# A gated recurrence with an FP4 feed-forward gate: queries kept unnormalised, and the prologue and the first two chunks put in another order

## The chip, the cores and the metric

One NeuronCore of a Trainium2 chip runs the whole kernel. The time is device microseconds of one execution, median of several. TensorE (PE) multiplies matrices into PSUM, VectorE (DVE), ScalarE (ACT) and GpSimd (POOL) work elementwise and reduce, SyncE (SP) issues most DMAs. Each engine runs its own instructions strictly in order; semaphores join them.

## The reference

```python
xn = layernorm(x)                                   # x: (16, 256, 128), no affine
# attention-like part: ctrl = xn @ W_ctrl + b_ctrl, cut into 9 parts
q, k, v = heads(dwconv_silu(q_in)), heads(dwconv_silu(k_in)), heads(dwconv_silu(v_in))   # 16 heads of 8
q = q * rsqrt(sum(q * q) + 1e-12)                   # per head
k = k * rsqrt(sum(k * k) + 1e-12)
def step(vec, S):                                   # 256 steps, one after the other
    vp   = vec.reshape(b, 64, 2) @ W_block          # 2x2 blocks
    rot  = rotate(vp, ang)                          # by cos and sin of the angle
    vec  = sigmoid(ug) * rot + (1 - sigmoid(ug)) * silu(cand)
    delta = v - einsum(S, k)
    S    = sigmoid(a) * S + sigmoid(be) * outer(k, delta)
    read = einsum(S, q)
m     = rmsnorm(reads, eps=1e-6) * rms_m            # per head of 8
vread = rmsnorm(vecs) * rms_v
s = (concat([m, vread]) @ W_out + b_out) * sigmoid(og)
# feed-forward part: inputs and weights of each product are rounded to FP4 in blocks of 16
g = silu(fp4_linear(silu(fp4_linear(xn, w_gate)) * fp4_linear(xn, w_up), w_down))
out = x + s * g
```

## The kernel before

The 256 steps are cut into 8 chunks of 32 (`CT`); a chunk holds all 16 batches, so 512 tokens. Inside a chunk two steps are taken at once: 16 *pair steps* (`NM`). The recurrence runs on VectorE with partitions = (batch, pair of heads): per pair step the products of state and keys (`MP`), their sums, the two deltas, the outer products (`D_B`) and the update of `S`; between them the two steps of the vector recurrence (`VP`). All this is a chain, and `pair_step` writes it out in order. Behind the delta of a pair step m a hook, `fill(ch, m)`, puts one other VectorE task: gate products of the feed-forward part (`h_mul`), scales (`x_scale`, `h_scale`), reciprocals (`inv_norms`), the dots that prepare the next chunk (`pair_dots`), reductions of the reads.

While VectorE runs chunk c, the other engines prepare chunks c+1 and c+2 and finish chunk c-1. Their order is written by hand in `before()` (the prologue) and `body(ch, c)`, once per engine; bodies 0, 1 and 2 have an order of their own, bodies 3 to 6 share one, 7 is the last. In the names, `nxt`, `nxt2`, `nxt3` are the chunks 1, 2 and 3 ahead, `prv` the one behind.

The preparation of a chunk: layer norm (`ln_...`), transpose on PE, ScalarE copies the transposed input to `XC` and `XNT` (`copy_xnt`), then PE's products in turn: queries, keys and values with the convolution folded into four taps (`project` with `w_tap`), the angle, the candidate, the gates, alpha and beta (`w_all`), all through two PSUM banks `PJ0`, `PJ1`, each read out by ScalarE (`evac_...`) before its next use. Queries and keys go through HBM scratch to change their layout: `store_qk`, `load_qk` into `LB`; the rotated rest goes the same way (`store_rest`, `z_scratch`, `load_rest`). In the new layout ScalarE squares queries and keys (`SQ`), PE sums the squares per head (`sumsq`), ScalarE takes the root into `sr`, VectorE the reciprocal, and GpSimd scales queries and keys (`prepb_norm`), multiplies their pairs, and after VectorE's sums (`pair_dots`) applies alpha and beta (`prepb_pair`). VectorE's chunk opens when those are done (`prepb`) and copies the keys to PSUM (`load_keys`). Chunk 0 does this in halves: keys in the prologue on VectorE (`prep_keys`), queries later on GpSimd (`prep_queries`). In chunk 0 the vector recurrence starts 6 pair steps late (`LAGS`), when the rest of chunk 0 has been loaded.

After a chunk GpSimd multiplies the stored states with the queries (`reads_odd`, `reads_even`, L649), VectorE sums (L1459), ScalarE squares, PE sums, ScalarE takes the root (`reads_sqrt`), VectorE the reciprocal, GpSimd scales. The feed-forward part of chunk c runs in between: `transpose_xq`, `gate_up` on PE, `silu_gate`, `h_mul`, the FP4 rounding (`h_scaled`, `h_offset`, `h_round`), `down` on PE with `copy_ht` on ScalarE between its transposes and its products.

## Time and profile before

| | |
|---|---|
| three runs | 504.37, 505.00, 505.22 us, median 505.0 |
| profiled execution | 503.71 us, its span 501.9 us |
| VectorE busy | 449.1 us (89%) |
| PE / POOL / ACT busy | 369.0 / 367.1 / 270.5 us |

Read the chunks from the instructions that copy the keys for pair steps 0 to 7 (`K_B<-KK`, L1564): VectorE opens chunks 0 to 4 at 37.18, 93.82, 152.29, 211.48 and 270.33. So chunks 0 to 3 take 56.6, 58.5, 59.2 and 58.9 us, the next three 52.9, 52.6 and 52.7. In a row of a timeline the number in brackets at the end is the idle time of the engine just before, with what ended it.

### The profile page before, as it was taken

The numbers are of one execution on the slowest core, as the hardware profiler recorded it, in microseconds if no ns is written. First come the engines' busy times: TensorE is split into PE (matmuls) and PEld (weight loads), VectorE is DVE, ScalarE is ACT, GpSimd is POOL, SyncE is SP. The second block draws the span as 40 slices with busy tenths as digits, with TensorE's granted clock in tenths as the row PEclk, the third lists the DMA queues.
The fourth block names the chain that finished last, engine by engine and source line by source line (L and its number), as shares of the span: only waits on it lengthen the run. The fifth ranks groups of instructions, "written<-read, shape, count | busy, mean of one in ns | idle before, by whom it ended". The sixth has DMA issues, their size and how long they took to land.

```text
span 501.9 us, 6116 instructions
## 1 busy us (share of the span) xinstructions
PE 369.0 (74%) x1329; PEld 221.0 (44%) x1329; DVE 449.1 (89%) x1695; ACT 270.5 (54%) x549; POOL 367.1 (73%) x295
## 2 busy tenths in 40 slices
PE   6758897685587788787876997698876476485636
PEld 2234444342263354553453646363644263273535
DVE  6769699699987899859999999999999999999984
ACT  4566785776369538862676359634634324133222
POOL 3642345978595989799598977997699859832962
PEclk9957999799989899798957897889759555575575
DMA  4222745420934057357604841293208210301233
GB/s 127 40 42 71 145 85 135 96 54 1 206 73 89 0 118 177 48 131 153 124 3 100 185 104 23 64 200 89 37 25 185 54 21 7 99 1 22 64 84 84
DMA packets 158250, 42.20 MB, mean 84 GB/s; under 512 B 141379, under 2 KB 156163, under 8 KB 158214
## 3 DMA queue, kind: packets, MB, share of 16 engines
q1 hardware_dynamic: 156390, 41.36, 38.6%
q10 hardware_dynamic: 1824, 0.46, 0.4%
q8 instruction: 11, 0.18, 0.1%
q14 instruction: 25, 0.20, 0.1%
HBM read 22.40 MB, written 19.14 MB: 83 GB/s over the span
## 4 chain that ended last, share of the span: by engine, by line
DVE 43%; PE 19%; POOL 13%; ACT 13%; issue 6%; DMA 3%; SPq 1%; ACTq 1%; POOLq 0%; DVEq 0%
DVE R L1459 6%; DVE S L1623 5%; DVE MP L1598 5%; POOL PQ L649 5%; DVE D_B L1605 4%; DVE D_B L1613 4%; DVE VP L1542 4%; PE PJ L1914 3%; DVE D_B L1549 3%; PE PJ L1926 3%; DVE S L1634 2%; PE GATE_B L1950 2%; DVE HID L1418 2%; DVE D_B L1391 2%; PE O_B L2022 1%
## 5 line engine op out<-in xcount | busy, mean ns | idle before, releaser
L1914 PE MATMUL PJ<-XC,w_tap 128*128 128x512 f32 x192 | 94.1, 634 | 4.3 <-ACT XC L954 3.8
L649 POOL TENSOR_TENSOR PQ<-S,Q 128x2048 f32<-128x2048 f32 (+4 forms) x25 | 73.7, 2977 | 3.5 <-DVE S L1634 3.5
L1542 DVE TENSOR_TENSOR VP<-LB,D_B 128x48 f32<-128x48 f32 x256 | 58.0, 227 | 4.6 <-DMA LB<-z_scratch 4.6
L1914 PEld LDWEIGHTS PJ<-XC,w_tap 128*128 128x128 f32 x192 | 38.6, 204 | 50.7 <-issue 47.5
L1623 DVE SCALAR_TENSOR_TENSOR S<-S,GA,D_B 128x64 f32<-128x64 f32 x256 | 59.4, 273 | 0.3
L1598 DVE TENSOR_TENSOR MP<-S,K_B 128x256 f32<-128x256 f32 x128 | 53.6, 419 | 3.7
L1613 DVE TENSOR_TENSOR D_B<-K_B,DT 128x256 f32<-128x256 f32 x128 | 54.1, 423 | 1.2
L1605 DVE TENSOR_REDUCE D_B<-MP 128x32 f32<-128x256 f32 x128 | 53.5, 418 | 0.3
L1992 PE MATMUL UP_B<-w_gu,XQT 128*128 128x352 f32 x64 | 30.9, 570 | 29.0 <-DVE HID L1418 26.1
L1549 DVE TENSOR_REDUCE D_B<-VP 128x16 f32<-128x48 f32 x256 | 51.5, 201 | 0.1
L1459 DVE TENSOR_REDUCE R<-PQ 128x256 f32<-128x2048 f32 (+5 forms) x18 | 38.8, 2155 | 6.2 <-POOL PQ L649 4.7
L603 POOL TENSOR_TENSOR HID<-HID,h_s 128x1408 f32<-128x1408 f32 x8 | 20.7, 2588 | 26.1 <-DVE h_s L1397 26.1
L1987 PE MATMUL GATE_B<-w_gu,XQT 128*128 128x352 f32 x64 | 28.4, 529 | 13.8 <-ACT SG L1077 6.6
L1917 PE MATMUL PJ<-XC,w_all 128*128 128x512 f32 (+1 forms) x64 | 34.4, 638 | 3.9 <-ACT ZV L976 2.6
L1634 DVE TENSOR_TENSOR S<-S,D_B 128x128 f32<-128x128 f32 x128 | 36.4, 285 | 0.3
L1926 PE MATMUL PJ<-YA,w_rot 128*128 128x512 f32 x32 | 22.4, 839 | 18.9 <-ACT RET L1012 18.8
L609 POOL TENSOR_TENSOR HID<-HM,HID 128x1408 f32<-128x1408 f32 x8 | 25.3, 3164 | 14.3 <-ACT HM L935 14.3
L1077 ACT ACTIVATE SG<-GATE_B 128x352 f32<-128x352 f32 x32 | 14.7, 460 | 38.3 <-PE UP_B L1992 38.2
L2022 PE MATMUL O_B<-w_dn,HQT 128*128 128x128 f32 (+1 forms) x192 | 33.7, 327 | 0.0
L2010 PE MATMUL T_B<-ident,HID 128*128 128x128 f32 (+1 forms) x96 | 20.8, 336 | 17.1 <-ACT HQT L1085 12.9
L1992 PEld LDWEIGHTS UP_B<-w_gu,XQT 128*128 128x128 f32 x64 | 12.9, 221 | 42.4 <-DVE HID L1418 34.5
L2022 PEld LDWEIGHTS O_B<-w_dn,HQT 128*128 128x128 f32 (+1 forms) x192 | 30.8, 239 | 1.0 <-ACT HQT L1085 0.9
(253 smaller groups left out, 962.0 us busy)
## 6 DMA issues: line engine op xcount, KB each, us to landing
z_scratch<-ZR SPq DMA_DIRECT2D x8, 768.0 KB, 4.6
LB<-z_scratch SPq DMA_DIRECT2D x8, 768.0 KB, 6.5
OC<-reads_scratch SPq DMA_DIRECT2D x16, 256.0 KB, 3.3
qk_scratch<-ZQ SPq DMA_DIRECT2D x7, 512.0 KB, 3.8
LB<-qk_scratch SPq DMA_DIRECT2D x7, 512.0 KB, 4.4
v_scratch<-ZV SPq DMA_DIRECT2D x8, 256.0 KB, 3.3
LB<-v_scratch SPq DMA_DIRECT2D x8, 256.0 KB, 3.7
reads_scratch<-VH SPq DMA_DIRECT2D x8, 256.0 KB, 3.6
```

What stands on the lines that cost most here:

```text
L649: g.tensor_tensor(PQ[x][:, m0:m1, :, 0:HD].rearrange("q m (h j) i -> q (m h) j i", j=HD), S[:, slot:slot + n].rearrange("q m h j i -> q (m ...
L1459: ins = v.tensor_reduce(R[:, x, m0:m1, :].rearrange("q m l -> q (m l)"), PQ[x][:, m0:m1, :, :].rearrange("q m l i -> q (m l) i"), AX.X, ADD)
L1542: v.tensor_tensor(VP[:, :, :].rearrange("q (g e) f -> q g e f", e=2), LB[p][:, :, 3:6, t].rearrange("q (g e) f -> q g e f", e=2), bcast(VR ...
L1549: v.tensor_reduce(VR[:, slot, :, 0:2], VP[:, :, :].rearrange("q (g e) f -> q g e f", e=2), AX.X, ADD)\
L1598: v.tensor_tensor(MP[:, :, :, :, :], bcast(S[:, slot], 1, 2), bcast(keys[:, 0:2, :].rearrange("q x (h i) -> q x h i", i=HD), 3, HD), MUL). ...
L1605: v.tensor_reduce(PD.rearrange("q l x -> q x l"), MP[:, :, :, :, :].rearrange("q x h j i -> q x (h j) i"), AX.X, ADD).then_inc(s["pred"], 1)
L1613: v.tensor_tensor(OP.rearrange("q x (h j i) -> q x h j i", j=HD, i=HD), bcast(keys[:, 2:4, :].rearrange("q x (h i) -> q x h i", i=HD), 3, HD),
L1623: ins = v.scalar_tensor_tensor(S[:, new, hl].rearrange("q j i -> q (j i)"), S[:, slot, hl].rearrange("q j i -> q (j i)"), GA[p][:, hl, m:m ...
L1634: v.tensor_tensor(S[:, new].rearrange("q h j i -> q (h j i)"), S[:, new].rearrange("q h j i -> q (h j i)"), OP[:, 1], ADD).then_inc(s["sta ...
L1914: ins = mm(o, w_tap[:, (TAP_OF if c else TAP_OF0)[u], j, :], XC[:, :, j:j + CT], start=(j == 0), stop=(j == TAPS - 1))
L1992: mm(UP_B[:, 0:F], XQT[:, t * 128:(t + 1) * 128], w_gu[:, 1, :], start=True, stop=True)\
L2022: ins = mm(O_B[:, u * 128:(u + 1) * 128], HQT[u % 2][0:w, n, :], w_dn[0:w, n, :], start=(n == 0), stop=(n == 2))
```

## The change

*Queries.* `q` is no longer divided by its norm. A read is linear in `q`, so the division drops out of the root-mean-square norm of the reads, up to its epsilon: the sum of the squares of a query, times 1e-6, is added to the mean square of the read in place of the constant 1e-6. For this ScalarE writes `q_sq` from the sums of squares (`query_squares`), and PE adds it to the mean square as a ninth product (`reads_meansq`); in the last chunk VectorE adds it, in two parts. GpSimd no longer scales queries: it reads even queries straight from `LB`, and ScalarE copies the odd ones (`queries_odd`). Root and reciprocal (`sr`) have half the size.

```diff
+            tt(KK[p][:, :, 0:2, :].rearrange("q m x (h i) -> q h i m x", i=HD),
+               LB[p][:, :, 1, :].rearrange("q (h i) (m x) -> q h i m x", i=HD, x=2),
+               bcast(sr[:, :, :].rearrange("q h (m x) -> q h m x", x=2), 2, HD), MUL).then_inc(s["prepb"], 1)
...
-            tt(PR[:, 1], q0, k0, MUL).then_inc(s["prepb"], 1)
+            tt(PR[:, 1], even(LB[p], 0).rearrange("q l m -> q m l"), k0, MUL).then_inc(s["prepb"], 1)
...
-            tt(heads_m(q0), heads_m(q0), coef_m(a0), MUL).then_inc(st, 1)
+            tt(Q[p][:, 0].rearrange("q m (h i) -> q h i m", i=HD), heads(even(LB[p], 0)), coef(a0), MUL).then_inc(st, 1)
...
+            def query_squares(ch):
+                if past(num(ch) - 2):
+                    act.wait_ge(s["rms_sum"], num(ch) - 2)
+                return a.activation(q_sq[num(ch) % 3][:, :, :], SS.rearrange("q (h t) -> q h t", h=2)[:, :, 0:CT], ACT.Identity,
+                                    bias=eps[:, 6:7], scale=1e-6)
...
             def norms_sqrt(ch):
                 c = num(ch)
                 act.wait_ge(s["ss_ready"], c + 1)
+                query_squares(ch)
...
+            def queries_odd(ch):
+                c, p = num(ch), ch[1]
+                act.wait_ge(*relaid(lb_qk, c))
+                if past(c - 1):
+                    act.wait_ge(s["reads"], 6 * (c - 2) + 4)
+                a.activation(Q[p][:, 1].rearrange("q m (h i) -> q h i m", i=HD), heads(odd(LB[p], 0)), ACT.Copy).then_inc(s["q_odd"], 1)
...
                 if c > 1:
-                    sp.wait_ge(s["prepb"], PREP * (c - 2) + (PREP if c == 2 else 2))
+                    sp.wait_ge(s["prepb"], PREP * (c - 1))
+                    sp.wait_ge(s["q_odd"], c - 1)
...
                 pool.wait_ge(s["state"], NM * c + NM)
+                pool.wait_ge(s["q_odd"], c + 1)
...
+                mm(RM.rearrange("q (x m h) -> q x m h", x=2, h=2), ident[:, :], q_sq[c % 3][:, :, :].rearrange("q h (m x) -> q x m h", x=2),
+                   start=False, stop=True).then_inc(s["rms_sum"], 1)
```

*VectorE.* The second layer norm is applied by VectorE in the prologue. In chunk 0 the queries' half reciprocal is gone, the other stands behind pair step 11 instead of 13, the dots behind 13 instead of 15. GpSimd's rotation product in body 0 goes behind the first half of the preparation.

```diff
                 angle_round((0, 0))
-                inv_norms_half(1, s["k0_st"], s["k0_ri"])
                 ln_inverse((0, 1))
+                ln_normal((0, 1))
+                first_inv_norms()
                 prep_keys(dve, v.tensor_tensor)
...
                 elif m == 9:
-                    inv_norms_half(0, s["st_ready"], s["ri_ready"])
                     ln_inverse(nxt2)
                 elif m == 10:
                     query_dots()
                 elif m == 11:
                     h_mul(ch, 1)
+                    inv_norms(nxt)
                 elif m == 13:
-                    inv_norms(nxt)
+                    pair_dots(nxt)
                 elif m == 14:
                     h_mul(ch, 2)
-                elif m == 15:
-                    pair_dots(nxt)
...
                     prep_queries(pool, g.tensor_tensor)
                     ret_cand(nxt)
+                    prepb_norm(pool, g.tensor_tensor, nxt)
                     rotations(nxt)
-                    prepb_norm(pool, g.tensor_tensor, nxt)
                     prepb_pair(pool, g.tensor_tensor, nxt)
```

*TensorE, prologue.* These are TensorE's instructions from the sums of the key squares (`SQ`) to the first weight transposes (`HID1`); `YA` holds the sines and cosines, `XN1` is chunk 1's normalised input. Before and after:

```order
L1961 MATMUL GATE_B<-SQ,ident 128x2x32 x8
L1926 MATMUL PJ1<-YA,w_rot 128x512
L1926 MATMUL PJ0<-YA,w_rot 128x512
L1914 MATMUL PJ1<-XC,w_tap 128x512 x4
L1903 MATMUL PJ0<-ident,XN1 128x128 x4
L2115 MATMUL GATE_B<-ident,HID1 128x128 x2
```

```order
L1996 MATMUL GATE_B<-SQ,ident 128x2x32 x8
L1947 MATMUL O_B<-XC,w_tap 128x512 x4
L1936 MATMUL T_B<-ident,XN1 128x128 x4
L1959 MATMUL PJ1<-YA,w_rot 128x512
L1959 MATMUL PJ0<-YA,w_rot 128x512
L2154 MATMUL GATE_B<-ident,HID1 128x128 x2
```

The query product (four taps) and the four transposes stand ahead of the rotation, and write to the free banks `O_B` and `T_B`.

*SyncE, prologue.* These are the DMAs from the load of chunk 0's values to that of its queries, before and after:

```order
L448 DMA LB0<-v_scratch 128x16x32
L457 DMA z_scratch<-ZR 128x16x96
L422 DMA qk_scratch<-ZQ 128x16x32
L410 DMA X<-hidden_in 32x4x128 x4
L465 DMA LB0<-z_scratch 128x16x96
L426 DMA LB0<-qk_scratch 128x16x32
```

```order
L443 DMA LB0<-v_scratch 128x16x32
L404 DMA X<-hidden_in 32x4x128 x4
L452 DMA z_scratch<-ZR 128x16x96
L416 DMA qk_scratch<-ZQ 128x16x32
L460 DMA LB0<-z_scratch 128x16x96
L420 DMA LB0<-qk_scratch 128x16x32
```

The four loads of chunk 2's input (`X`) go ahead of the store of the rest.

*ScalarE, body 1.* This is the stretch behind chunk 1's last gate activation (`SG1`): the angle (`YA`, `YN`), the input offset (`XM`), the copies of the transposed hidden rows (`HQT`), the read-out of the down products (`GL`). Before and after:

```order
L1077 ACTIVATE SG1<-GATE_B 128x352
L992 ACTIVATE YA<-PJ1,ang_bias 128x512
L916 ACTIVATE YN<-YA,eps 128x512
L918 ACTIVATE YN<-YN,eps 128x512
L933 ACTIVATE XM<-XH 128x512
L935 ACTIVATE XM<-XM,eps 128x512
L1084 ACTIVATE HQT0<-T_B 128x256
L1085 ACTIVATE HQT0<-T_B 96x128
L1084 ACTIVATE HQT1<-T_B 128x256
```

```order
L1101 ACTIVATE SG1<-GATE_B 128x352
L1108 ACTIVATE HQT0<-T_B 128x256
L1109 ACTIVATE HQT0<-T_B 96x128
L990 ACTIVATE YA<-PJ1,ang_bias 128x512
L1108 ACTIVATE HQT1<-T_B 128x256
L1109 ACTIVATE HQT1<-T_B 96x128
```

The first copy follows the gate directly; the angle stands behind it, its rounding behind the fourth copy, the input offset behind the squares of the reads. Further on the hidden rows' offset goes behind the sine, the squares and the copy of the odd queries.

## Rows read from the trace of the kernel before

**Rows 1.** Stretches, chunk 4: length, busy us (instructions) by engine, clock, DMA share, GB/s

```profile
270.30:323.20 52.90, 44.53 (x177) 28.37 (x177) 51.96 (x204) 32.31 (x71) 46.90 (x37) 0.87 0.45 97
```

**Rows 2.** Waits of VectorE: line <- what ended them: total us, times, longest

```profile
DVE R L1459 <- POOL PQ L649: 4.7, 1, 4.7
DVE VP L1542 <- DMA LB<-z_scratch: 4.6, 1, 4.6
...
DVE sr L1423 <- ACT sr L1054: 3.0, 1, 3.0
...
DVE rq L1466 <- ACT rq L1106: 1.8, 1, 1.8
```

**Rows 3.** Timelines, chunk 1's preparation: start, length, engine, line, tiles [idle before]

```profile
47.76 0.62 ACT L954 ACTIVATE XC<-PJ 128x512 f32<-128x512 f32 x1
...
76.52 0.37 ACT L1054 ACTIVATE sr<-GATE_B,eps 128x128 f32<-128x128 f32 x1
...
81.49 0.94 DVE L1423 RECIPROCAL sr<-sr 128x128 f32<-128x128 f32 x1
...
82.51 1.27 POOL L297 TENSOR_TENSOR Q<-LB,sr 128x512 f32<-128x512 f32 x1 [2.16 <-DVE sr L1423]
...
88.54 0.32 POOL L318 TENSOR_TENSOR BC<-CQ,ABL 128x64 f32<-128x64 f32 x1 [1.61 <-DVE CQ L1439]
...
93.82 0.69 DVE L1564 COPY K_B<-KK 128x512 f32<-128x512 f32 x1 [3.72 <-POOL LB L334]
...
96.20 1.54 PE L1992 MATMUL UP_B<-w_gu,XQT 128*128 128x352 f32 x2 [4.12 <-DVE HID L1418]
```

**Rows 4.** Timeline of VectorE in the prologue

```profile
5.67 1.11 DVE L1497 TENSOR_SCALAR XN<-X,ln_sd 128x128 f32<-128x128 f32 x4
...
24.95 2.42 DVE L1448 TENSOR_SCALAR YN<-YA 128x512 f32<-128x512 f32 x1 [2.52 <-ACT YA L992]
31.87 0.55 DVE L1427 RECIPROCAL sr<-sr 128x64 f32<-128x64 f32 x1 [4.50 <-ACT sr L1046]
```

**Rows 5.** Timeline of GpSimd in the prologue

```profile
24.54 2.55 POOL L773 TENSOR_TENSOR PQ<-PQ 128x1120 f32<-128x1120 f32 x1
...
28.67 2.10 POOL L776 TENSOR_TENSOR HID<-PQ,wq_s 128x1120 f32<-128x1120 f32 x1
```

**Rows 6.** Timelines of the engines on the way of chunk 0's rest

```profile
38.64 2.04 PE L1926 MATMUL PJ<-YA,w_rot 128*128 128x512 f32 x2 [7.16 <-ACT RET L1012]
...
42.43 0.60 ACT L1063 ACTIVATE ZR<-PJ 128x512 f32<-128x512 f32 x1 [1.11 <-PE PJ L1926]
...
43.17 2.35 POOL L725 TENSOR_TENSOR ZR<-ZR,UPD 128x1024 f32<-128x1024 f32 x1 [3.29 <-ACT ZR L1063]
...
45.63 0.39 SPq L457 DMA_DIRECT2D z_scratch<-ZR  x1
...
48.20 4.44 SPq L410 DMA_DIRECT2D X<-hidden_in  x4
52.69 0.56 SPq L465 DMA_DIRECT2D LB<-z_scratch  x1
...
58.68 0.24 DVE L1542 TENSOR_TENSOR VP<-LB,D_B 128x48 f32<-128x48 f32 x1 [4.57 <-DMA LB<-z_scratch]
```

**Rows 7.** The page's costliest groups (count, busy, mean ns) and DMA issues (us to landing)

```profile
L1914 PE MATMUL PJ<-XC,w_tap 128*128 128x512 f32 x192 | 94.1, 634 | 4.3 <-ACT XC L954 3.8
...
z_scratch<-ZR SPq DMA_DIRECT2D x8, 768.0 KB, 4.6
```

**Rows 8.** Waits of ScalarE from 134 to 162 us

```profile
ACT HQT L1084 <- PE T_B L2010: 3.2, 3, 1.3
...
ACT GL L1092 <- PE O_B L2022: 1.0, 1, 1.0
```

**Rows 9.** Timeline of ScalarE: root of chunk 3's norms

```profile
161.68 0.37 ACT L1054 ACTIVATE sr<-GATE_B,eps 128x128 f32<-128x128 f32 x1
```

**Rows 10.** Timeline of VectorE at the end: sums of the last reads

```profile
488.42 0.25 DVE L1490 TENSOR_REDUCE rq<-RS 128x12 f32<-128x96 f32 x1
```

More of the change, by code:

```diff
@@ L27 @@
 KPAIRS = 8
-PREP = 15
+PREP = 14
 LN_ACT, LN_POOL, ANG_ACT = 2, 4, 1
@@ L125, in build @@
         SQ = sb("SQ", [128, LO, 2 * CT])
-        sr = sb("sr", [128, 2, 2 * CT])
+        sr = sb("sr", [128, 2, CT])
+        q_sq = [sb(f"q_sq{n}", [128, 2, CT]) for n in range(3)]
         Q = [sb(f"Q{p}", [128, 2, NM, LO]) for p in range(2)]
@@ L2029, in out_gate @@
                     pe.wait_ge(s["gt"], c)
+                else:
+                    pe.wait_ge(s["pj_evac"], EVAC0["q"])
                 if past(c - 1):
```

183 lines of the change are left out of this document (99 added, 84 removed).

## The prediction

> **What bounds the kernel now.** I read VectorE's waits first, then busy time by chunk, then the timelines of the engines that end the waits. VectorE is busy for 89% of the span and runs 16 pair steps per chunk in order, so a microsecond counts only if it is VectorE's own work or a wait of it. In the middle chunks it does not wait: chunk 4 takes 52.9 us and VectorE is busy for 51.96 of them [rows 1], 3.3 us per pair step. The waits that can be won lie in chunks 0 to 3: 4.6 us for the transfer of the rest (`z_scratch`), 1.8 us for the root of the reads, 3.0 us for the root of chunk 3's norms, 4.7 us for the products of the reads on GpSimd [rows 2], and 3.72 us at the opening of chunk 1, which starts at 93.82 [rows 3]. Each is the end of a chain through ScalarE, TensorE, GpSimd and SyncE's queue.
>
> **Part 1: the prologue.** VectorE takes over the second layer norm (two small operations that it already did, now earlier, and four of 128 columns: 1.11 us [rows 4]). They fall into the 4.50 us in which it waits for the key root, which ends at 31.87 [rows 4], and cost nothing. If that cover were gone, they would cost 1.1 us.
>
> What could spoil the cover is GpSimd: a VectorE operation of this kind that started at 24.95 took 2.42 us, and it ended 0.28 us after GpSimd's operation of 24.54 to 27.09 [rows 4, 5]. GpSimd works again until 30.77 [rows 5]. If the norm is held until then, it ends at 31.9 instead of 28.8, at the very end of its cover: 0.1 to 0.5 us of cost, and the keys start where they did. I take nothing for it. The Trainium skill ("SBUF — State Buffer", Who interferes with whom) speaks against this edit: one pair of ports is shared by VectorE and GpSimd, and whichever starts second is blocked until the other's instruction ends. The slow row agrees with it; by that rule the sum below is up to 0.5 us smaller, by the plain 1.11 us row it is unchanged.
>
> **Part 2: the rest of chunk 0 arrives earlier.** TensorE stands idle for 7.16 us in front of the rotation, waiting for ScalarE's gates [rows 6]. Eight tap products at a mean of 634 ns are 5.1 us [rows 7], so the query product and the four transposes fit into that hole, in banks of their own. The rotation then follows them on an engine that is already running. Today the two rotations run from 38.64 until the second copy can start at 42.43, 3.8 us, on an engine that has just idled, and the copy ends at 43.03 [rows 6]. How much faster they are on an engine that comes from work no row says: not at all (43.0), or, since the clock has two levels, 1.2 and 2.4 GHz, up to twice as fast (41.0, less a little). I take 41.9, near the middle. GpSimd's product (2.35 us) ends at 44.4 instead of 45.52 and the store is issued at 44.5 instead of 45.63 [rows 6].
>
> On SyncE's queue the four X loads, issued over 4.44 us from 48.20, stood between that store and the load of the rest at 52.69 [rows 6]. Moved ahead of the store they wait for the second layer norm alone (done by 32) and fill an empty queue. A store of this kind takes 4.6 us to land [rows 7], so the load goes at 49.1; it took 6.0 us (52.69 to 58.68 [rows 6]) and lands at 55.1. VectorE gets there at 54.1 (58.68 less 4.57 [rows 6]). **Wait 1.0 instead of 4.57: 3.6 us**, between 2.5 (copy at 43.0: only the X loads' delay goes) and 4.5.
>
> **Part 3: unnormalised queries.** In chunk 0 the queries' half reciprocal (0.55, as at 31.87) goes and the full one (0.94) becomes a half one [rows 3, 4]: **0.9 us**. GpSimd loses the 1.27 us scaling of the queries [rows 3] in every chunk. ScalarE gains a copy of 256 columns and a scaling of 64 per chunk: between its 0.37 us for 128 columns [rows 3] and 0.60 for 512 [rows 6] each; I take 0.4 and 0.3. TensorE's ninth small product for the mean square hides in its idle time. Three waits are new. GpSimd's products of the odd reads wait for ScalarE's copy, which is made a chunk ahead. The load of the next queries and keys waits for the whole preparation of two chunks before, which is as old. And TensorE, late in chunk 0, waits for chunk 0's query squares (its own 2 us of products between two ScalarE steps); behind it stand the last gate product, the next input's transposes and chunk 2's key product. Today TensorE idles 4.12 us a little later, at 96.20 [rows 3], waiting for VectorE, so 2.5 us of delay there have cover; without it, chunk 2's keys and ScalarE behind them come 2.5 us later, still ahead of chunk 1's reciprocal in slot 9.
>
> **Part 4: chunk 1 opens without a wait.** VectorE would finish chunk 0 at 90.1 (93.82 less 3.72 [rows 3]), less 4.5 from parts 2 and 3: 85.6. The keys must be ready by then. The reciprocal moves two pair steps forward, some 6 us: 81.49 less 6 less 4.1 is 71.4. From there GpSimd: key scaling 1.27, two products, 75.0; the rotation product, now behind them, 2.35, 77.4; the dots, also two steps forward, 78.1; then what took 88.54 to 93.78 [rows 3], 5.2: 83.3. That leaves 2.3 us of slack. ScalarE's root has to be there at 71.4; now it is ready at 76.89, 4.6 us before VectorE takes it [rows 3]. Chunk 1's products hang on ScalarE's copy of the transposed input at 47.76 [rows 3]; this moves to about 39.5, right behind the gates that end at 38.6 [rows 6], by 8 us. About half of that is lost again, because the queries' store must free its buffer before ScalarE may write chunk 1's queries: the root comes near 70. **The 3.72 us go**; chunk 1 opens 3.6 + 0.9 + 3.72 = 8.2 us earlier.
>
> **Part 5: chunks 1 to 3.** In chunk 1 ScalarE follows VectorE's gate products, so its chain starts 8.2 us earlier too, plus 0.4 for the shorter reciprocal. Then comes the reordered stretch: between the copies of the transposed hidden rows ScalarE waits 3.2 us for TensorE, and 1.0 us more before the last read-out [rows 8]. The new order puts the first copy straight behind the gate and the angle and its rounding into these gaps: I count 2.5 us won, less 0.7 for the new work, 1.8 us. The read's root is then ready before VectorE asks (1.8 us of wait gone), but the root of chunk 3's norms, at 161.68 [rows 9], still ends the next wait: there VectorE is 8.2 + 0.4 + 1.8 = 10.4 us ahead, and the wait stays near 3 us. In chunk 2 the new copy stands in front of the offset that GpSimd waits for, and that GpSimd chain ends the 4.7 us wait in chunk 3: 0.4 us back. From chunk 4 on each shorter reciprocal gives at most 0.4 us in three chunks, 1.2 in all; part of it will turn into waiting for GpSimd, so 0.8. The tail gains two additions on VectorE, priced by the sum of 0.25 us [rows 10], of which the second lies on the end's chain: 0.25 back, bounds 0 and 0.5.
>
> **Sum.** 10.4 - 0.4 + 0.8 - 0.25 = 10.5 us. The profiled execution took 503.7 us (span 501.9): 493.2. The median of the runs is 1.3 us higher: **494.5 us**. With the ends of the parts alone (2.5 or 4.5; 0 to 1.2; 0 to 0.5; the 1.8 between 0 and 2.5) it runs from 491.9 to 498.6.
>
> **Rivals.**
> 1. The lead stays in front (17%): chunk 1 opens 8 us earlier, but ScalarE's chain to 161.68 hangs on something that does not move with it (GpSimd's hidden-row products, or the input offset, which ScalarE now makes later and GpSimd waits for). Then the 3.0 us wait grows to 7 or 8. For it: in that stretch ScalarE, TensorE and GpSimd hand work to each other at every step. Against: I found no link there that is not released by VectorE. Half the lead is left: about 499.5.
> 2. The rest lands as late as now (12%): the store of the queries and the load of the rest share the queue and the transfer slows by what the X loads gave back. 3.6 us lost: about 498.
> 3. Slower (6%): VectorE now asks for chunk 1's root two steps earlier, in order, with the recurrence behind it. Each microsecond that the root is later than 71.4 is a microsecond of wait. At 81.9 the whole gain is used up; at 84 the kernel takes 507. That needs ScalarE to be 5 us later than today's 76.89, for instance held at its first query read-out by the store of chunk 0's queries. Against: its input comes 8 us sooner.
> 4. More than forecast (5%): the waits of 3.0 and 4.7 us shrink as well, because TensorE no longer idles into its lower clock level: about 491.
>
> **How the numbers follow.** The forecast's own case has 60%, 492 to 498. A difference under 0.2% (1 us) can't be told from none here. Cases 1, 2 and 4 and the forecast are faster; a little of case 1 ends at no change. Faster 0.90, same 0.04, slower 0.06. The range leaves out the slower case and the far ends of cases 1 and 4: 491.5 to 500.5.
>
> **What would show it.** Right: the store of the rest at 44 to 45, its load right behind at 49, VectorE's wait for it about 1 us; chunk 1's keys copied at 85 to 87 without a wait; the reciprocal in chunk 0 at 71 to 72 without a wait; ScalarE's root for chunk 3 near 151; chunk 4 opening 9 to 10 us earlier. Wrong: a VectorE wait for `sr` in chunk 0 (case 3), a rest that lands after 57 (case 2), or a lead at chunk 4 that is half of the lead at chunk 1 (case 1).

## The result, and the profile after

| | before | changed | changed, a second time |
|---|---|---|---|
| median (executions) | 505.11 us (4) | 499.17 us (4), 498.29 to 500.02 | 497.17 us (6), 495.70 to 499.41 |
| before, in the same rounds | | 505.11 us (4) | 505.56 us (17) |
| ratio to before, 95% interval | | 0.9866, 0.9836 to 0.9896 | 0.9846, 0.9812 to 0.9880 |
| profiled execution, its span | 503.71, 501.9 us | 498.96, 496.9 us | 496.06, 493.9 us |

Faster by 1.3 to 1.5%: by the medians 5.9 us in the first set and 8.4 in the second, where 10.5 were forecast. Both medians lie in the range (491.5 to 500.5), 4.7 and 2.7 us above the forecast 494.5. Ratios leave out executions more than 1.5% above the fastest of their kernel; medians do not. Profiles of the changed kernel are of the first execution (498.96 us) unless another is named.

VectorE's waits in the whole kernel (line <- what ended them: total us, times, longest), after, against [rows 2] and two more lines of the kernel before, which stand below:

```profile
DVE R L1489 <- POOL PQ L644: 7.2, 3, 5.0
DVE HID L1448 <- ACT SG L1101: 5.0, 4, 3.8
...
DVE sr L1453 <- ACT sr L1046: 3.1, 1, 3.1
DVE ln_sd L1407 <- ACT ln_sd L909: 2.9, 1, 2.9
```

```profile
DVE HID L1418 <- ACT SG L1077: 2.9, 3, 2.1
...
DVE ln_sd L1377 <- ACT ln_sd L911: 1.1, 1, 1.1
```

`R` are the sums of the reads; `SG` is ScalarE's gate activation, for which VectorE's gate products (`HID`) wait; `sr` is the root of the chunk's norms, `ln_sd` the root of a layer norm. The wait for the rest fell from 4.6 to 0.4 us, those at chunk 1's opening (3.72) and for the reads' root (1.8) are gone. In their place SG, ln_sd and the reads' products have grown. The lead, that is VectorE's opening of a chunk in the profile of before less that in another profile, tells where:

| lead at chunk (us) | 1 | 2 | 3 | 4 | 5 | 6 | 7 | end of span |
|---|---|---|---|---|---|---|---|---|
| changed | 8.9 | 10.3 | 7.2 | 6.8 | 5.6 | 5.7 | 5.0 | 5.0 |
| changed, second time | 9.8 | 11.2 | 7.3 | 8.3 | 8.5 | 8.5 | 8.0 | 8.0 |

Leads are taken against one profile of the kernel before. Two more profiles with its prologue and first two chunks (the runs below that add products to it) open chunk 1 at 93.09 and 92.38 instead of 93.82, so a lead by itself is good to 1 or 1.5 us; the difference of two rows is not touched by this.

So most of the gain was made ahead of chunk 2. In the first execution three microseconds of it were lost inside chunk 2 and the rest in small pieces later; in the second 3.9 were lost inside chunk 2, and 1.0 came back in chunk 3.

**The prologue and chunk 0.** VectorE's norm and the two engines beside it (timelines: start, length, engine, line, tiles, in brackets idle time before), against [rows 4, 5]:

```profile
29.10 2.09 POOL L774 TENSOR_TENSOR HID<-PQ,wq_s 128x1120 f32<-128x1120 f32 x1
...
31.05 0.31 ACT L1046 ACTIVATE sr<-GATE_B,eps 128x64 f32<-128x64 f32 x1 [2.57 <-PE GATE_B L1996]
...
29.19 2.85 DVE L1532 TENSOR_SCALAR XN<-X,ln_sd 128x128 f32<-128x128 f32 x4
31.96 0.54 DVE L1457 RECIPROCAL sr<-sr 128x64 f32<-128x64 f32 x1
```

The norm's four operations took 2.85 us beside GpSimd's 2.09, against 1.11 [rows 4]: the first of them alone 2.08, ending at 31.27 just behind GpSimd's at 31.19, the three others 0.34 each. The four end when the key root had been ready for 0.6 us. Chunk 0 opens at 37.18 as in the profile of before; in the two other profiles with the prologue of before it opens at 36.16 and 36.03, in the changed kernel's second at 36.74. The way of the rest, chunk 1's preparation and the root for chunk 3, against [rows 6, 3, 9]:

```profile
37.94 2.62 PE L1959 MATMUL PJ<-YA,w_rot 128*128 128x512 f32 x4 [3.00 <-ACT RET L1010]
...
40.60 0.60 ACT L1087 ACTIVATE ZR<-PJ 128x512 f32<-128x512 f32 x1 [0.90 <-PE PJ L1959]
...
43.79 0.39 SPq L452 DMA_DIRECT2D z_scratch<-ZR  x1
...
48.42 0.56 SPq L460 DMA_DIRECT2D LB<-z_scratch  x1
...
54.49 0.23 DVE L1577 TENSOR_TENSOR VP<-LB,D_B 128x48 f32<-128x48 f32 x1 [0.38 <-DMA LB<-z_scratch]
...
69.23 0.31 ACT L1046 ACTIVATE sr<-GATE_B,eps 128x64 f32<-128x64 f32 x1
...
71.55 0.54 DVE L1453 RECIPROCAL sr<-sr 128x64 f32<-128x64 f32 x1
...
84.95 0.68 DVE L1599 COPY K_B<-KK 128x512 f32<-128x512 f32 x1
...
151.60 0.31 ACT L1046 ACTIVATE sr<-GATE_B,eps 128x64 f32<-128x64 f32 x1
```

**Chunk 2.** This is TensorE in the kernel before, from the sums of squares for chunk 3 to the second tap product of the next input:

```profile
157.29 2.05 PE L1950 MATMUL GATE_B<-SQ,ident 128*128 128x128 f32 x16 [2.71 <-ACT SQ L1033]
...
159.87 1.98 PE L1926 MATMUL PJ<-YA,w_rot 128*128 128x512 f32 x4
161.79 1.12 PE L2034 MATMUL O_B<-bog_row,ones_row 1*128 1x512 f32 x2
...
170.17 5.24 PE L1914 MATMUL PJ<-XC,w_tap 128*128 128x512 f32 x8
...
176.69 0.86 PE L1992 MATMUL UP_B<-w_gu,XQT 128*128 128x352 f32 x2 [0.68 <-DVE HID L1418]
177.38 3.17 PE L1914 MATMUL PJ<-XC,w_tap 128*128 128x512 f32 x7
```

The same stretch in the changed kernel, and its granted clock (stretches as in [rows 1]; the clock is the third number from the end):

```profile
143.82 2.05 PE L1985 MATMUL GATE_B<-SQ,ident 128*128 128x128 f32 x16 [0.22 <-ACT SQ L1033]
...
149.61 3.78 PE L1959 MATMUL PJ<-YA,w_rot 128*128 128x512 f32 x4 [3.30 <-ACT RET L1010]
153.32 2.07 PE L2073 MATMUL O_B<-bog_row,ones_row 1*128 1x512 f32 x2
...
161.21 3.60 PE L1947 MATMUL PJ<-XC,w_tap 128*128 128x512 f32 x8
...
167.79 0.86 PE L2029 MATMUL UP_B<-w_gu,XQT 128*128 128x352 f32 x2 [2.39 <-DVE HID L1448]
168.49 5.30 PE L1947 MATMUL PJ<-XC,w_tap 128*128 128x512 f32 x8
```

```profile
148.00:160.00 12.00, 10.13 (x23) 5.12 (x23) 5.06 (x22) 10.69 (x20) 12.00 (x5) 0.57 0.23 49
...
168.00:174.00 6.00, 6.00 (x13) 2.57 (x12) 5.93 (x19) 0.64 (x2) 5.92 (x5) 0.72 0.41 109
```

Before, the rotation and the output gate's rows ran at the full level, and only the first tap product (5.24 us for eight) met the lower one; TensorE was done with it in time for VectorE. After, the angle's chain is earlier, the sums follow the products with a gap of only 0.22 us, and TensorE's idle time gathers in one piece of 3.30 us in front of the rotation. From there the clock is at 0.50 (its level of 1.2 GHz): the rotation takes 3.78 instead of 1.98 us, the rows 2.07 instead of 1.12. ScalarE's output gate (`GT`, out of the bank `O_B` that these rows open) then waits for TensorE where it did not, and VectorE for ScalarE:

```profile
157.44 0.60 ACT L1024 ACTIVATE GT<-O_B 128x512 f32<-128x512 f32 x1 [1.24 <-PE O_B L2075]
...
179.51 0.60 ACT L1116 ACTIVATE GL<-O_B 128x512 f32<-128x512 f32 x1 [1.02 <-PE O_B L2059]
...
159.84 0.52 DVE L1448 TENSOR_TENSOR HID<-SG,UP_B 128x352 f32<-128x352 f32 x1 [3.76 <-ACT SG L1101]
...
194.63 0.18 DVE L1407 RECIPROCAL ln_sd<-ln_sd 128x4 f32<-128x4 f32 x1 [2.92 <-ACT ln_sd L909]
```

The second low stretch, behind 2.39 us of idle time, now meets the second tap product, and that one is awaited: the copies of the hidden rows and GL stand behind it. GL came at 186.70 before, so its lead is 7.2 us where VectorE's had been 8.9 at the gate product in front. GpSimd's preparation and ScalarE's norm follow GL, and 7 us is the lead of everything from there to chunk 3.

The second execution meets the low level at other products of chunk 2:

```profile
148.65 3.62 PE L1959 MATMUL PJ<-YA,w_rot 128*128 128x512 f32 x4 [3.30 <-ACT RET L1010]
152.20 1.14 PE L2073 MATMUL O_B<-bog_row,ones_row 1*128 1x512 f32 x2
...
166.68 4.92 PE L1947 MATMUL PJ<-XC,w_tap 128*128 128x512 f32 x8
...
200.00 2.08 PE L2101 MATMUL UP_B<-w_os,OC 128*128 128x128 f32 x8
...
202.17 0.69 DVE L1545 TENSOR_TENSOR SM<-UP_B,V 128x512 f32<-128x512 f32 x1 [2.01 <-PE UP_B L2101]
```

Behind the same 3.30 us of idle time the rotation is slow again, but the low level ends near 153 us (in the first execution near 159), ahead of the rows. ScalarE does not wait for them, and VectorE's wait for SG is 2.53 instead of 3.76: the slow rotation by itself costs VectorE nothing, the slow rows do. From the root to SG ScalarE then works without a pause, 6.5 us (150.65 to 157.17), as in the kernel before (161.68 to 168.25). The tap product is slow as in the first execution and the wait for ln_sd is 2.91. Instead of the rows the output sums (`UP_B`) are slow, their products 2.08 us for 1.16 in the first execution, and VectorE waits 2.01 us for them.

### The profile page after: what moved, and what is told of

It is laid out like the page before. It is cut to its first block, busy times and chain, and to the rows that moved or that the text cites. A ratio compares the mean times of both kernels' runs of the same rounds, so it can differ in the third digit from the quotient of the medians.

```text
span 496.9 us, 6161 instructions
## 1 busy us (share of the span) xinstructions
PE 379.5 (76%) x1343; PEld 224.6 (45%) x1343; DVE 450.4 (91%) x1700; ACT 272.2 (55%) x560; POOL 359.9 (72%) x288
## 4 chain that ended last, share of the span: by engine, by line
DVE 38%; PE 28%; POOL 12%; ACT 12%; issue 6%; DMA 3%; ACTq 1%; SPq 0%; POOLq 0%; DVEq 0%
PE PJ L1947 7%; DVE R L1489 6%; POOL PQ L644 5%; DVE S L1658 4%; DVE MP L1633 4%; DVE D_B L1640 4%; DVE D_B L1648 4%; DVE VP L1577 3%; PE PJ L1959 3%; DVE D_B L1584 3%; PE GATE_B L1985 2%; PE PJ L1950 2%; DVE S L1669 2%; POOL ZR L722 2%; PE UP_B L2029 2%
## 5 line engine op out<-in xcount | busy, mean ns | idle before, releaser
L1947 PE MATMUL PJ<-XC,w_tap 128*128 128x512 f32 x184 | 91.9, 645 | 5.3 <-ACT XC L952 3.3
L1947 PEld LDWEIGHTS PJ<-XC,w_tap 128*128 128x128 f32 x184 | 37.6, 209 | 50.2 <-issue 45.4
L1950 PE MATMUL PJ<-XC,w_all 128*128 128x512 f32 (+1 forms) x64 | 36.0, 663 | 3.6 <-ACT ZV L974 2.4
L1959 PE MATMUL PJ<-YA,w_rot 128*128 128x512 f32 x32 | 23.6, 878 | 18.5 <-ACT RET L1010 18.5
L2024 PE MATMUL GATE_B<-w_gu,XQT 128*128 128x352 f32 x64 | 29.6, 549 | 6.2 <-ACT SG L1101 4.9
L2029 PEld LDWEIGHTS UP_B<-w_gu,XQT 128*128 128x128 f32 x64 | 12.9, 221 | 41.2 <-DVE HID L1448 32.9
L2059 PE MATMUL O_B<-w_dn,HQT 128*128 128x128 f32 (+1 forms) x192 | 30.2, 301 | 0.0
L2047 PE MATMUL T_B<-ident,HID 128*128 128x128 f32 (+1 forms) x96 | 19.8, 322 | 13.0 <-ACT HQT L1109 9.2
L2009 PE MATMUL T_B<-RS,ident 128*128 128x64 f32 x112 | 19.0, 342 | 12.0 <-ACT RS L1123 7.5
```

What stands on the lines that cost most here:

```text
L1947: ins = mm(o, w_tap[:, (TAP_OF if c else TAP_OF0)[u], j, :], XC[:, :, j:j + CT], start=(j == 0), stop=(j == TAPS - 1))
L1950: ins = mm(PJ[u % 2][0:w, :].rearrange("q (b t) -> q b t", t=CT), w_all[:, col:col + w], XC[:, :, BACK:], start=True, stop=True)
L2029: mm(UP_B[:, 0:F], XQT[:, t * 128:(t + 1) * 128], w_gu[:, 1, :], start=True, stop=True)\
```

## The experiments

Theory C: what was lost behind chunk 2's root was lost to TensorE's lower clock level at places where its products are awaited. Theory A: to ScalarE's added work. Intervals are of the ratio to the kernel before. Executions of one kernel lie up to 7 us apart (494.82 to 501.83 in the first run below), so waits in the profiles decide more than the times do.

**Filling the idle time in front of the rotation.** In `transpose_xq`, for chunk 2's input:

```diff
-                for t in range(NG):
+                for t in list(range(NG)) * (6 if c == 2 else 1):
                     ins = tr(T_B[:, t * 128:(t + 1) * 128], XH[:, t * 128:(t + 1) * 128], ident[:, :])
```

> The changed kernel, but TensorE writes chunk 2's four input transposes six times over instead of once (the same values into the same bank), so that it works through most of the 3.30 us in which it idled in front of chunk 3's rotation at 149.61. Theory C (clock): the lead got lost in chunk 2 because TensorE's granted clock fell to 0.50 after that idle time, from 149 to 159 us. Then the rotation takes about 2.0 instead of 3.78 us, the two rows of the output gate 2.3 instead of 4.1, ScalarE no longer waits 1.24 us for O_B, VectorE's wait for SG in chunk 2 shrinks from 3.76 to about 2.5, chunk 3 opens near 203.0 instead of 204.26 and the kernel takes about 498.0 us (1.2 less than the changed kernel's 499.2). Rival A (ScalarE's own added work, the copy of the odd queries and the scaled squares, holds its chain): filling TensorE changes nothing, SG wait 3.7, 499.2 us.

497.67 us, 0.9860 (0.9821 to 0.9899). TensorE, then VectorE in its profile:

```profile
150.15 1.98 PE L1959 MATMUL PJ<-YA,w_rot 128*128 128x512 f32 x4 [1.13 <-ACT RET L1010]
...
161.08 4.75 PE L1947 MATMUL PJ<-XC,w_tap 128*128 128x512 f32 x8
167.80 3.60 PE L1947 MATMUL PJ<-XC,w_tap 128*128 128x512 f32 x8
...
159.16 0.52 DVE L1448 TENSOR_TENSOR HID<-SG,UP_B 128x352 f32<-128x352 f32 x1 [2.53 <-ACT SG L1101]
```

The numbers are C's, to a tenth. The low stretch moved to the first tap product, as in the kernel before, and the wait for ln_sd fell too (1.26): chunk 3 opens at 201.85 (203.0 expected), with a lead of 9.6 instead of 7.2 us. A expected no change. The wait for SG proves less than it seems, for it is 2.53 in the changed kernel's second execution too, with nothing filled. What the fill does by itself is seen at the rotation: 1.98 us in the three profiles that fill this idle time (this one and two below), 3.58 to 3.78 in the seven that leave 3.3 us of it in front of the rotation.

**ScalarE's offset back in front of the sine (body 1).**

```diff
+                    h_offset(ch)
                     sine(nxt2)
                     squares(nxt2)
                     queries_odd(nxt)
-                    h_offset(ch)
```

> The changed kernel with ScalarE's hidden-row offset in body 1 back where it was, in front of the sine instead of behind the copy of the odd queries. No work is added or removed; the sums of squares then reach TensorE some 2.8 us later and split its idle time in front of chunk 3's rotation into two. Theory C: no idle time of 3.3 us in one piece, the granted clock stays at 1.00, the rotation takes about 2.0 us, VectorE's SG wait in chunk 2 about 2.5 instead of 3.76, about 498.0 us in all. Rival A: ScalarE has the same work to do in the same stretch, nothing changes, 499.2 us.

497.27 us, 0.9834 (0.9803 to 0.9865). The wait for SG is 2.54 as expected, but the clock did not stay up: the idle time now lies ahead of the sums of squares, and these meet the low level. This is TensorE there:

```profile
148.49 3.78 PE L1985 MATMUL GATE_B<-SQ,ident 128*128 128x128 f32 x16 [2.99 <-ACT SQ L1033]
```

The wait for the root is 4.66 instead of 3.08 for it, and chunk 3's lead 7.8. Moving the idle time about moves the loss.

**The gate product, first at the wrong places, then at the right ones.** In `gate_up`, with the first condition and then the second (the notes behind # are not in the code):

```diff
-                mm(GATE_B[:, 0:F], XQT[:, t * 128:(t + 1) * 128], w_gu[:, 0, :], start=True, stop=True)
+                for _ in range(3 if t == 3 and c in (1, 2) else 1):            # first
+                for _ in range(3 if (c, t) in ((2, 2), (3, 3)) else 1):        # second
+                    mm(GATE_B[:, 0:F], XQT[:, t * 128:(t + 1) * 128], w_gu[:, 0, :], start=True, stop=True)
```

> The changed kernel, but the fourth gate product of chunks 1 and 2 is written three times over instead of once (the same values into the same bank), in the 2.4 and 1.9 us in which TensorE waits there for VectorE before the up product. Theory C: the tap product behind each takes 3.6 us instead of the 5.3 us seen at 168.49 and 233.41; ScalarE's read-out GL comes at about 177.8 instead of 179.51; VectorE's wait for ln_sd in chunk 2 falls from 2.92 to about 1.2, the wait for the reads' products in chunk 3 stays near 5 and the one of 1.1 in chunk 4 shrinks; the kernel takes 496.3 to 497.5 us. Rival A: waits and time as in the changed kernel, 499.2 us.

> The test that the run on the fourth gate product of chunks 1 and 2 missed, at the places where TensorE does wait for VectorE ahead of a slow product: the third gate product of chunk 2 (idle 2.39 us before 167.79) and the fourth of chunk 3 (1.89 before 232.71) are written three times. Theory C: the tap products behind them take 3.6 instead of 5.3 us, the read-out GL comes 1.7 us earlier against VectorE's h_mul in front of it, the wait for ln_sd in chunk 2 is 1.2 instead of 2.92; the SG wait of 3.76 stays; about 497.3 us. Rival A: 5.3 goes, the waits stay, 499.2.

The first named the wrong gate products: TensorE does not wait for VectorE there, the tap product meant is as slow as without it (4.96 us), and its 497.11 us, 0.9859 (0.9824 to 0.9895), says nothing about C. The second: 494.52 us (494.07 to 498.53), 0.9807 (0.9772 to 0.9842). TensorE in its profile:

```profile
165.69 0.86 PE L2030 MATMUL UP_B<-w_gu,XQT 128*128 128x352 f32 x2 [1.21 <-DVE HID L1448]
166.39 3.60 PE L1947 MATMUL PJ<-XC,w_tap 128*128 128x512 f32 x8
```

Both tap products take 3.60 (the second at 229.45), and VectorE's wait for ln_sd is 1.27 (1.2 expected). The wait for SG was expected to stay at 3.76 and is 2.54: up to the tap product this execution runs like the changed kernel's second one (chunk 2 opens 11.1 and 11.2 us ahead, the low level lies at 149 to 153 us in both), and that is the one to compare it with. There the wait for ln_sd is 2.91, and the lead 7.3 us at chunk 3 and 8.3 at chunk 4; here it is 9.7 and 10.7. So filling this idle time is worth 2.4 us up to chunk 4, and the forecast's lead is there with all of ScalarE's added work in place: A is not needed.

The wait for ln_sd is 2.91 to 2.92 in four profiles that keep the idle time there (the changed kernel twice and the two runs below that undo a part), and 1.26 to 1.49 in the four that fill it. In the first two runs above the tap product ran at the full level and the low one lay elsewhere (1.26 and 1.30); in the wrongly placed one the slow tap product is paid for in two waits, 1.15 for SG and 1.72.

In chunks 5 and 6 this execution gave back 3.4 us, with waits for SG of 1.70 and 2.10, and it ends 7.3 us ahead, where the unfilled one ends 8.0 ahead. Against the second set of the changed kernel (0.9812 to 0.9880) the intervals overlap: a gain in time is not shown.

**The control: the same gate products in the kernel before.**

> A control: the kernel before with the same two gate products written three times. There TensorE waits only 0.68 us in chunk 2 at this place, and the slow tap product (170.17, 5.24 us) stands in front of it, not behind. Theory C: no gain, 504.5 to 506 us, chunk 4 opens within 0.7 us of 270.33. If the gate products help for another reason than the clock behind them (say, they delay VectorE's or ScalarE's next work to a better moment), the kernel before gains some 4 us too: about 501.

504.74 us, 0.9993 (0.9970 to 1.0015); chunk 4 opens at 269.65 (270.33 before), but chunk 2 had opened as much earlier: between the two it takes 118.05 us, and 118.04 in the kernel before. No gain: in chunk 2 the tap product behind the filled place runs at the full level anyway; in chunk 3, where it falls from 4.45 to 3.60 us, the wait for the reads' products falls by 1.9 us, and VectorE's other waits in the two chunks grow by 2.0.

**Filling everything, in the changed kernel and in the one before.** The input transposes of chunks 2 to 6 six times, the gate products that wait for VectorE in chunks 2 to 5 three times, and in bodies 2 to 5 the bias row of the output sums twice more (`fill_bias` writes it to `UP_B`, as `final_reads` does later):

```diff
+                    fill_bias(prv2)
                     reads_meansq(prv)
+                    fill_bias(prv2)
                     sumsq(nxt2)
```

> The changed kernel with TensorE kept at work in the idle times ahead of the slow stretches of chunks 2 to 6: each transpose of an input in front of a rotation is written six times, the gate products that wait for VectorE (third of chunks 2 to 5, fourth of chunk 3) three times, and the bias row of the output sums is written ahead of the products for the mean square and ahead of the sums of squares. No result changes. Theory C (clock): the low-clock time between 142 and 370 us (some 40 us of rows in the changed kernel's profile) falls to under 10, the lead of 10 us at chunk 2's opening is kept instead of shrinking to 7.2 and 5.6, VectorE's waits in chunk 2 (3.76 for SG, 2.92 for ln_sd) fall to about 2.5 and 1.2, chunk 4 opens near 260.5 instead of 263.54 and the kernel takes 493 to 495 us, what the prediction forecast. Rival A (ScalarE's added work holds the chain): clock high, waits as in the changed kernel, 499 us. Rival B (the added products themselves delay the chain): above 499 us.

> The kernel before with the same added products in the same idle times. It tells whether the low clock held the kernel before too. VectorE's waits in chunks 2 and 3 there (3.0 for the root, 2.1 for SG, 1.1 for ln_sd, 4.7 for the reads' products) come from chains with one slow stretch of TensorE (203 to 207 us) in them: theory C expects up to 1.5 us less from that one, 503.0 to 505.0 us; so the change is worth about 10 us between the two filled kernels against 5.9 between the plain ones. If the filled kernel before gains as much as the filled changed one (5 us or more), the clock explains the time of both and not the lead that the change lost.

503.99 us (0.9975, 0.9947 to 1.0003) and 515.13 us (1.0162, 1.0107 to 1.0216). Up to chunk 4 theory C's numbers came: SG 2.53, ln_sd 1.49, chunk 4 opens at 260.80. From there rival B decides, and the low-clock time did not go: the mean clock from 142 to 370 us is 0.86, after 0.83 in the changed kernel. TensorE and ScalarE in front of chunk 5:

```profile
307.80 4.80 PE L1973 MATMUL T_B<-ident,XH 128*128 128x128 f32 x24
315.86 3.39 PE L1959 MATMUL PJ<-YA,w_rot 128*128 128x512 f32 x4 [3.27 <-ACT RET L1010]
...
312.64 0.60 ACT L1094 ACTIVATE XQT<-T_B 128x512 f32<-128x512 f32 x1 [5.53 <-PE T_B L1973]
```

From body 3 on ScalarE copies these transposes before it makes the gates that the rotation waits for, and at the low level six copies take 4.80 us (2.78 in the first run above); the rotation is later by them and waits its 3.27 us all the same. The clock had fallen ahead of the sums of squares (3.78 us) although bias rows stood directly in front of them. The filled kernel before lost its time in the same late chunks: its profiled execution (518.34 us) opens chunk 4 at 269.61 and ends 14.6 us late. From chunk 1's opening to chunk 4's it takes 177.2 us filled and 176.5 plain: up to there the fill gains nothing in it.

**Undoing the two parts of the prologue and chunk 0.**

```diff
-                load_x((1, 0))
                 store_rest((0, 0))
                 store_queries()
+                load_x((1, 0))
```

> The changed kernel with one part undone: the four loads of chunk 2's input stand again behind the two stores on SyncE's queue. Expected by the prediction's part 2: their issue (4.4 us before) delays the load of chunk 0's rest from 48.4 to about 52, VectorE waits about 4 us for it instead of 0.38, chunk 1 opens about 3.5 us later (88.5) and, since every chain behind hangs on VectorE, the kernel takes about 502.7 us. Rival: the lead of chunk 1 is capped downstream by something that does not move with VectorE (the prediction's case 1); then the loss is given back in the waits of chunks 2 and 3 and the kernel takes 499.2 to 500.5 us.

500.47 us, 0.9916 (0.9887 to 0.9946), where about 502.7 was expected. This is SyncE's queue in it:

```profile
43.59 0.40 SPq L452 DMA_DIRECT2D z_scratch<-ZR  x1
...
45.72 3.97 SPq L404 DMA_DIRECT2D X<-hidden_in  x4
49.73 0.56 SPq L460 DMA_DIRECT2D LB<-z_scratch  x1
```

The loads take 3.97 us to issue, but most of that falls into the 4.6 us in which the store has to land anyway: the load of the rest is 1.3 us later, VectorE's wait 2.29 instead of 0.38 (about 4 expected), chunk 1 opens 1.5 us later (3.5 expected). So the loads are worth 1.9 us of part 2's 4.2; the other half is left, by difference, for the earlier rotation. Behind that the loss grew, with the clock lower than in the changed kernel's profile (0.62 at 72 to 78 and 0.65 at 78 to 86 us, 0.72 and 1.00 there): the span is 500.4 for 496.9 us.

```diff
-                    prepb_norm(pool, g.tensor_tensor, nxt)
                     rotations(nxt)
+                    prepb_norm(pool, g.tensor_tensor, nxt)
...
                 elif m == 11:
                     h_mul(ch, 1)
-                    inv_norms(nxt)
                 elif m == 13:
-                    pair_dots(nxt)
+                    inv_norms(nxt)
...
+                elif m == 15:
+                    pair_dots(nxt)
```

> The changed kernel with the order of chunk 0's end undone: VectorE's reciprocal behind pair step 13 instead of 11, its dots behind 15 instead of 13, GpSimd's rotation product ahead of the preparation again. By part 4 of the prediction, with the times of the changed kernel's profile: the reciprocal at about 77, the dots at about 83.5, GpSimd's row from the dots to the last read 5.5 us: VectorE waits 3 to 4 us at chunk 1's opening (88.5 instead of 84.95), and the kernel takes about 502.5 us if the lead carries on. Rival: chunk 1's opening is held by something else (the products of chunk 0, the load of chunk 1's rest) and opens by 86 without a wait; 499 to 500 us.

500.19 us, 0.9895 (0.9865 to 0.9925). VectorE at chunk 1's opening:

```profile
87.87 0.69 DVE L1599 COPY K_B<-KK 128x512 f32<-128x512 f32 x1 [3.75 <-POOL LB L334]
```

The wait is back at the expected size, and so part 4's price is shown. In time it costs 1 to 3 us against the two sets without the edit (499.17 and 497.17), where the expectation was about 502.5. The profile that shares its clock in the prologue and chunk 0 is the changed kernel's second: against that one chunk 1 opens 3.8 us later (84.06 there) and the span, 498.6 for 493.9, is 4.7 longer, so in this pair the wait carries on to the end.

**Both kinds of fill together, and the changed kernel again.**

> The changed kernel with the two kinds of added products that shortened a wait, and no others: the input transposes in front of chunk 3's rotation written six times, the third gate product of chunk 2 and the fourth of chunk 3 three times. Theory C: no low clock between 149 and 159 us nor behind 168 and 233 us; VectorE's waits in chunk 2 are about 3.1, 2.5 and 1.3 us, chunk 4 opens near 259.8 (10.5 us ahead of the kernel before) in this run and in most; 493.5 to 495.5 us, steadier than the gate products alone (494.07 to 498.53). If the added transposes only shift the slow stretch to where it costs as much: 496 to 498 us.

> The changed kernel as it is, a second time, in the same rounds as the two others, for the size of the gap: theory C expects 498 to 500 us, with its slow stretches of TensorE at about the same places (behind 149, 168 and 233 us), chunk 4 opening between 262.5 and 264. If they lie at random from one execution to the next, chunk 4 opens anywhere from 260 to 264, and the median is within 1.5 us of the kernel with the gate products.

498.87 us, 0.9848 (0.9809 to 0.9887), and 497.17. The first missed: of its six executions two took 494.48 and 494.98, four 498.67 to 499.61. In its profile (499.44 us) the two waits came as expected, 2.53 for SG and 1.49 for ln_sd, but chunk 2 opens only 9.1 us ahead, the wait for the root is 4.24 instead of about 3.1, and chunk 4 opens at 263.18 instead of near 259.8. The second fell in the same way into 495.70 to 496.06 and 498.27 to 499.41; its median lies below the expected 498 to 500, and chunk 4 opens at 262.02 in it, just ahead of 262.5.

The profiles tell the two kinds apart before any of the fills begins. Clock of the changed kernel in a stretch of chunk 0, in the execution of 498.96, then in that of 496.06 us:

```profile
72.00:78.00 6.00, 5.08 (x17) 3.12 (x16) 5.96 (x30) 3.11 (x7) 5.53 (x6) 0.72 0.16 45
```

```profile
72.00:78.00 6.00, 5.08 (x21) 2.78 (x20) 5.96 (x31) 2.40 (x6) 5.58 (x8) 1.00 0.22 63
```

In the same program the low level lies at 39 to 42 and 73 to 76 us in one execution and not in the other. Three profiles have it low at 72 to 78 us (0.54 to 0.72: the changed kernel, the one with the offset moved, the one with both fills): 498.96 to 499.44 us, with 4.5 to 5.0 us of lead at the end of the span. In five it is at 1.00 there (the changed kernel's second, the fill of the rotation, the two of the gate products, and the last run below): 496.06 to 496.80 us, and 7.1 to 8.0 of lead. So in these eight the end goes with the early clock and not with the fills of chunks 2 and 3. The way from the one to the other is not shown. With the clock low at 73, ScalarE reads out chunk 2's queries (the expectation below calls them keys) at 81.27 instead of 78.85, and the lead at chunk 2 is 10.3 instead of 11.2 us; but at chunk 3 the two executions are level (7.2 and 7.3), and the 3 us between them arise in chunks 3 to 6.

**Filling the idle time of the prologue and chunk 0 as well.** In `transpose_xn` and `gate_up`:

```diff
+                for t in list(range(NG)) * (6 if c == 1 else 1):
...
+                for _ in range({(0, 1): 3, (0, 2): 2, (2, 2): 3, (3, 3): 3}.get((c, t), 1)):
```

> The changed kernel with added products in TensorE's idle time of the prologue and chunk 0 as well: the transposes of chunk 1's input written six times (idle 3.0 us in front of the rotation at 37.9), the second gate product of chunk 0 three times and the third twice (idle 2.2 and 1.2 us), besides the two gate products of chunks 2 and 3. In the profiles so far executions of the changed kernel are of two kinds, told apart by where the clock is low up to 76 us: with it low at 39 to 42 and 73 to 76 us ScalarE reads out chunk 2's keys at 84.2 (81.3 in the first profile), with it high there at 78.9, and the spans are 496.9 to 497.4 against 493.9 to 494.8 us. Theory C: with the idle time filled, no low clock between 36 and 80 us in any execution, chunk 2 opens 10.9 to 11.3 us ahead of the kernel before, and nearly all executions take 493.5 to 495.5 us. If the two kinds come from somewhere else, executions stay spread from 494 to 499.5 us.

495.76 us (495.35 to 496.74), 0.9806 (0.9782 to 0.9831). The stretch from 72 to 78 us in it (38 to 44 us is at 1.00 too):

```profile
72.00:78.00 6.00, 5.08 (x20) 2.68 (x20) 5.96 (x30) 3.50 (x7) 5.58 (x8) 1.00 0.19 55
```

The clock is low at 63 to 66 us instead, where none was expected up to 80. The five executions lie within 1.4 us, where the changed kernel's ten lie within 4.3, and none lies in the upper group (498.27 to 500.02). The lead at chunk 2 is 11.0. They lie 1 us above what was expected: in the profile the wait for SG in chunk 2 is 3.97, for the low level behind the unfilled 3.30 us lasts from 149 to 158 us here and takes in the rows (2.07). The interval is below that of the changed kernel's first set (from 0.9836) and overlaps the second (from 0.9812). The ratio is also that of the kernel with the two gate products alone (0.9806 and 0.9807), which has one execution of six above 497. What this run shows is a narrower spread in five executions; a gain by the early fill itself is not shown.

## Why the prediction was right and wrong

- **Part 1** was right in its bound: up to 0.5 us was named, nothing was taken, and the root had to wait 0.6 us for the norm. In the profile of before the root itself came later, so that the keys start at the same time; against the two other profiles of that prologue (36.16 and 36.03 for 36.72 to 37.28 in the changed kernel and its edits) about 0.6 us is lost. The rule cited there (the Trainium skill, "SBUF — State Buffer", Who interferes with whom) agrees: the first operation of the norm took 2.08 us and ended with GpSimd's, the other three 0.34 each. The section says it only of VectorE instructions in a two-port mode or with two inputs from SBUF, a condition that the prediction leaves out; no run here shows the mode.
- **Part 2** came out near its upper end: copy at 41.2 (41.9 forecast), store at 43.79 (44.5), load at 48.42 (49.1), wait 0.4 instead of 1.0: 4.2 us for 3.6. Its reason for a faster rotation did not hold: the rotation does not follow work, TensorE stands idle for 3.00 us in front of it. It took 2.62 us or, in the second execution, 1.98, for 3.75 before, and it starts 0.7 us earlier, which the sum did not have.
- **Parts 3 and 4** were right: the lead at chunk 1 is 8.9 (8.2 forecast), the reciprocal at 71.55 (71.4), GpSimd's last preparing operation ends at 83.3 (83.3), the root is ready at 69.5 (near 70), and there is no wait. ScalarE's copy of the odd queries takes 0.63, not 0.4 us. The change also puts ScalarE and TensorE in another order in body 0, which the section on it does not list: chunk 1's keys are read out and its squares taken earlier, chunk 0's query squares later. The root's time rests on this too, and no run takes it back by itself.
- **Part 5, first half**, was right in its events: the reads' root is no wait any more, chunk 2 opens 10.3 us ahead, the root for chunk 3 comes at 151.60 (near 151) and its wait is 3.08 (near 3). The size is partly luck: chunk 1 itself gave 1.4 us (57.1 for 58.5), not 0.4 + 1.8, and the 0.7 us that chunk 1 opened earlier than forecast made up for it.
- **Part 5, second half, is the step that failed.** From "there VectorE is 8.2 + 0.4 + 1.8 = 10.4 us ahead" the sum went on with 0.4 back in chunk 3 and 0.8 won in chunks 4 to 6, that is, with all chains behind keeping their durations. In chunk 2 alone 3.0 us went back: VectorE's waits there are 9.8 us (3.08, 3.76, 2.92) against 6.2 (2.97, 2.13, 1.10); the shorter reciprocal gives 0.4 of that back. Of the 1.6 for SG, 1.24 is ScalarE's wait for O_B at the low clock, the rest the shorter reciprocal in front; the 1.8 for ln_sd is the 1.7 us of the tap product at the low clock. In the second execution 3.9 us went back there, 1.8 of them for ln_sd and 2.0 for the slow output sums. The wait for ln_sd went where the idle time ahead of the tap product was filled, that for SG where the rows ran at the full level, filled or not. Chunk 3 gave back 0.4, the forecast's size, in this execution, but won 1.0 in the other; chunks 4 to 6 lost 1.8 and 0.3.
- **The tail** cost nothing: chunk 7 to the end takes 73.43 us, 73.44 before.
- **The ends of the sum** come, from the parts as listed there, to 492.2 and 498.5, not 491.9 and 498.6; nothing hangs on it. That the first set's 499.17, outside these ends, still lies in the range is due to the room left for the rivals.
- **Rivals.** The first one's price, half the lead for 499.5, is what the first set measured; its mechanism was not it, for the root did follow the lead and the loss came behind it. The second (the rest as late as now) and the third (chunk 1's root late) did not happen. The fourth counted on TensorE's clock to add to the gain; it took from it.
- **The signs** named beforehand came to within a microsecond in the first execution, except the last: chunk 4 opened 6.8 and 8.3 us earlier, not 9 to 10.
- What the prediction left out is which products the low stretches meet: over chunk 2 the clock is 0.91 before and 0.84 after, in both executions, and no term had it.

Open: what takes back 2 to 3 us in chunks 5 and 6 in some executions. The waits there (for SG, for the reads' products) follow rotations at the low level, but the only fill tried there delayed them. Because of this the loss in chunk 2 does not by itself account for the time that is missing at the end: the profile that kept 10.7 us of lead to chunk 4 ended 7.3 us ahead. Why the clock starts in one of two ways was not tried either.

## What to carry to other kernels

A lead that one engine wins is worth what the longest circuit behind it passes on, and the circuit's durations are not constants: read TensorE's granted clock at the products that are awaited, not as a mean of the chunk. Work moved forward on other engines can gather TensorE's idle time into one piece in front of an awaited product. Filling that piece shortened the wait here where nothing waited for the filler, and cost time where something did; that a shorter wait in one chunk shortens the whole kernel has to be measured by itself. Compare two profiles only when they run alike up to the place of the edit. Before a change of 1% is judged, run the kernel twice: here two sets of the same kernel differ by 2 us.

## What the runs showed of the hardware

- TensorE at its lower level took 3.78 instead of 1.98 us for the rotation, 3.78 instead of 2.05 for the sums of squares, and up to 5.3 instead of 3.60 for eight tap products of which only a part met it.
- The low stretches of one program lie at different places in different executions (72 to 78 us: 0.72 and 1.00) and last for different times behind the same idle time (behind 3.30 us: to 159 us in one execution, to 153 in the other). Executions of that program took between 495.70 and 500.02 us; how much of this the clock makes is not shown.
- The clock fell ahead of the sums of squares (3.78 us) with two bias rows directly in front of them too.
- Four VectorE operations of 128x128 took 2.85 us beside a GpSimd operation of 2.09, the first of them 2.08 and the others 0.34 each; four of that size took 1.11 us without it [rows 4].
